# The window mask moves from TensorE's matmuls to an add by VectorE in PSUM, the weight loads change order, and the engines' stage orders are rewritten

## The diff under test

VectorE adds the mask, in float32, to the scores in PSUM before it takes the row maximum; TensorE's two mask matmuls, the bf16 mask and the bf16 identity go, and each score matmul now starts its own accumulation. The next layer's weights are loaded in the order k, q, v, with v ahead of the stage's value moves and not after them. The order of work within a stage is rewritten on TensorE, ScalarE, VectorE and GpSimd, with the ring's order to match: the attention matmuls, the row maximum's neighbours, the transposes and the scaling of the normalised q and k stand at other places, and GpSimd scales two of the four quarters one stage later.

```diff
@@ stage_fills: order of the ring
             fills += [("v", g, 0)] * tile_there(g)
-            fills += [("v", g, 1)] * tile_there(g)
-            fills += [("t", g - 1, 1)] * tile_there(g - 1)
...
             fills += [("t", g - 1, 3)] * tile_there(g - 1)
             fills += [("t", g - 1, 2)] * tile_there(g - 1)
+            fills += [(k, up, 0) for k in ("gate", "lin")] * (up is not None)
+            fills += [("t", g - 1, 1)] * tile_there(g - 1)
+            fills += [("v", g, 1)] * tile_there(g)
...
@@ sync: weights of the next layer
+                    if last_of_layer:
+
+                        sp.wait_ge(k_full, 2 * (g + 1))
+                        load_qkv(l + 1, 1, s_wk)
                         sp.wait_ge(q_full, 2 * (g + 1))
                         load_qkv(l + 1, 0, s_wq)
-                        sp.wait_ge(k_full, 2 * (g + 1))
-                        load_qkv(l + 1, 1, s_wk)
+                        sp.wait_ge(v_full, 2 * (g + 1))
+                        load_qkv(l + 1, 2, s_wv)
...
-                    if t == TILES - 1 and b == B - 1 and l + 1 < DEPTH:
-                        load_qkv(l + 1, 2, s_wv)
@@ gpsimd
+                    if tile_there(g - 1):
+                        scale_qk(g - 1, 1)
+                        scale_qk(g - 1, 0)
+                    if tile_there(g):
+                        add_terms(g, 1)
                     if tile_there(g - 2):
                         scale_p(g - 2, 0)
                         scale_p(g - 2, 1)
                     if tile_there(g):
-                        add_terms(g, 1)
                         add_terms(g, 0)
                         inverse_norms(g)
-                        scale_qk(g, 1)
                         scale_qk(g, 3)
-                        scale_qk(g, 0)
                         scale_qk(g, 2)
@@ scores
-                        for par in range(2):
-
-                            nc.tensor.matmul(sc_ps[:, par, :], ident_bf[:, :], mask_bf[:, int(t > 0), :, :],
-                                             start=True, stop=False, skip_group_check=True)
...
-                                    start=False, stop=True, skip_group_check=True)
+                                    start=True, stop=True)
@@ TensorE's stage, as it is after (added and kept lines)
                     if tile_there(g):
+                        project_k(g, 1)
                         project_k(g, 0)
                         project_v(g, 0)
                     if tile_there(g - 1):
                         transpose_qk(g - 1, 3)
                     if tile_there(g):
                         project_q(g, 1)
                     if tile_there(g - 1):
                         transpose_qk(g - 1, 2)
+                    if up is not None:
+                        ffn_up(up, 0)
                     if tile_there(g):
                         project_q(g, 0)
+                    if tile_there(g - 3):
+                        attend(g - 3, 0)
+                    if tile_there(g - 1):
+                        transpose_qk(g - 1, 1)
+                    if tile_there(g):
+                        project_v(g, 1)
...
+                    if tile_there(g - 3):
+                        attend(g - 3, 1)
+                    if tile_there(g - 1):
+                        transpose_qk(g - 1, 0)
...
+                    if tile_there(g - 1):
+                        scores(g - 1, 0)
                     if tile_there(g - 2):
                         transpose_p(g - 2, 0)
...
+                    if tile_there(g - 1):
+                        scores(g - 1, 1)
...
                     if tile_there(g - 2):
                         transpose_p(g - 2, 1)
@@ vector: row_max
                     dve.wait_ge(sc_full, g + 1)
+                    scored = sc_ps[:, :, :].rearrange("p a n -> p (a n)").rearrange("p (h k) -> p h k", k=64)
+                    has_prev = int(g % TILES > 0)
+                    nc.vector.tensor_tensor(scored, scored, mask_f[:, has_prev:has_prev + 1, :].to_broadcast([P, HEADS, 2 * WIN]), ALU.add).then_inc(sc_masked, 1)
+                    dve.wait_ge(sc_masked, g + 1)
                     nc.vector.tensor_reduce(smax[:, :], sc_ps[:, :, :].rearrange("p a n -> p (a n)").rearrange("p (h k) -> p h k", k=64), AX.X, ALU.max).then_inc(max_ready, 1)
@@ vector: the stage
                     if tile_there(g - 2):
                         row_max(g - 2)
...
                     if tile_there(g):
-                        sum_squares(g, 1)
+                        rotate(g, 1)
                     if up is not None:
                         ffn_gated(up, 0)
+                    if tile_there(g):
+                        sum_squares(g, 1)
                     if tile_there(g - 2):
                         row_sum(g - 2)
-                    if tile_there(g):
-                        rotate(g, 1)
-                    if down is not None:
-                        add_ffn(down)
...
+                    if down is not None:
+                        add_ffn(down)
+                    if out_0 is not None:
+                        add_attention(out_0, 0)
```

## The program it belongs to

```python
# DEPTH=6, HEADS=16, DIM_HEAD=64, WINDOW=32, INNER=1024
for i in range(DEPTH):
    x = attn_layer(shift_tokens(x), Wqkv[i], q_scale[i], k_scale[i], Wo[i]) + x
    x = ffn_layer(shift_tokens(x), ln_g[i], ln_b[i], W1[i], b1[i], W2[i], b2[i]) + x

def attn_layer(x, Wqkv, qs, ksc, Wo):
    q, k, v = split(x @ Wqkv)                 # 128 -> 3 x 1024
    q = l2norm(q) * qs;  k = l2norm(k) * ksc  # per head, then rotary tables
    ...
    out = local_attention(q, k, v)            # windows of 32, each with the one before it
    return out @ Wo

def local_attention(q, k, v):
    mask = (it < jb) | (it > jb + w) | (jb == -1)
    sim = einsum('bhwie,bhwje->bhwij', bq, bk2) * QK_SCALE
    sim = where(mask, -finfo.max, sim)
    return einsum('bhwij,bhwje->bhwie', softmax(sim, -1), bv2)

def ffn_layer(x, g, bln, W1, b1, W2, b2):
    a, gate = split(layernorm(x) @ W1 + b1)   # 128 -> 2 x 341
    return a * gelu(gate) @ W2 + b2
```

## The kernel as it stood

| what | value |
|---|---|
| median of 3 runs | 2058.47 us (2055.76 to 2065.01) |
| profiled execution | 2059.67 us, span 2057.6 us |
| TensorE busy | 1890.4 us (92%) |
| VectorE busy | 1348.7 us (66%) |
| ScalarE busy | 1188.7 us (58%) |
| GpSimd busy | 1201.5 us (58%) |
| granted TensorE clock, mean | 0.958 |

### One profiled run, no edit

The page is one execution under the profiler, slowest core; times in us unless marked ns, Lnnn a source line. Parts: engine busy times, 40 slices in busy tenths (PEclk is TensorE's granted clock), DMA queues, the critical chain, the costliest instruction groups (busy, mean ns, idle before and its releaser), DMA issues. The chain is left out here.

```text
span 2057.6 us, 71282 instructions
## 1 busy us (share of the span) xinstructions
PE 1890.4 (92%) x30632; PEld 1191.6 (58%) x30632; DVE 1348.7 (66%) x1564; ACT 1188.7 (58%) x2030; POOL 1201.5 (58%) x1291
## 2 busy tenths in 40 slices
PE   5867999899999899998999998999989999986898
PEld 5734666565666466665656664666656566653444
DVE  5646777677777577776677775777766777742533
ACT  4425666466766666664667656666746676553333
POOL 0118777667776677776677766777766777630000
PEclk9979999999999999999999999999999999997888
DMA  1023222222222322223222222222232222201000
GB/s 46 0 86 74 69 63 64 82 62 73 72 61 64 79 70 73 62 64 82 64 72 72 62 63 78 71 72 61 66 83 62 73 72 62 64 20 46 6 5 11
DMA packets 84770, 125.11 MB, mean 61 GB/s; under 512 B 26208, under 2 KB 31976, under 8 KB 84336
## 3 DMA queue, kind: packets, MB, share of 16 engines
q1 hardware_dynamic: 84464, 120.64, 23.2%
HBM read 21.98 MB, written 1.05 MB: 11 GB/s over the span
## 5 line engine op out<-in xcount | busy, mean ns | idle before, releaser
L318 POOL TENSOR_TENSOR qkn<-t 128x1024 f32<-128x1024 f32 x192 | 452.5, 2357 | 258.7 <-DVE t L715 251.5
L309 POOL TENSOR_TENSOR qkn<-qkn,rn 128x512 f32<-128x512 f32 x384 | 392.5, 1052 | 14.6 <-POOL rn L303 1.3
L711 DVE TENSOR_TENSOR t<-qk_ps,rot 128x1024 f32<-128x1024 f32 x192 | 229.1, 1193 | 110.7 <-ACT sq L585 109.6
L326 POOL TENSOR_TENSOR pn<-pexp,rden 128x512 f32<-128x512 f32 x192 | 196.2, 1043 | 171.6 <-DVE rden L699 171.6
L585 ACT ACTIVATE sq<-qk_ps 128x1024 f32<-128x1024 f32 x192 | 196.7, 1025 | 147.9 <-PE qk_ps L383 125.2
L447 PEld LDWEIGHTS sc_ps<-prT,v_win 64*64 64x64 f32 x12288 | 199.8, 136 | 126.0 <-issue 125.8
L725 DVE TENSOR_REDUCE sums<-sq 128x16 f32<-128x1024 f32 x192 | 233.1, 1214 | 43.2 <-ACT sq L585 37.5
L578 ACT COPY prT<-ring 128x512 f32<-128x512 f32 x192 | 112.2, 584 | 243.2 <-PE ring L431 243.2
L398 PE MATMUL ring<-ident,qkn 128*128 128x128 f32 x1536 | 228.0, 282 | 23.2 <-POOL qkn L309 18.7
L715 DVE TENSOR_TENSOR t<-qk_ps,rot 128x1024 f32<-128x1024 f32 x192 | 232.9, 1213 | 0.0
L447 PE MATMUL sc_ps<-prT,v_win 64*64 64x32 f32 x12288 | 221.2, 221 | 7.8 <-DVE pr L687 6.4
(11 more groups left out here) (238 smaller groups left out, 2836.6 us busy)
## 6 DMA issues: line engine op xcount, KB each, us to landing
v_win<-v_tok SPq DMA_DIRECT2D x1488, 64.0 KB, 2.0
wqkv<-in_w_qkv SPq DMA_DIRECT2D x18, 512.0 KB, 4.1
wo<-in_w_o SPq DMA_DIRECT2D x6, 512.0 KB, 3.9
w<-in_w SPq DMA_DIRECT2D x6, 341.0 KB, 3.3
w<-in_w SPq DMA_DIRECT2D x6, 192.0 KB, 3.0
r_xtok<-in_x SPq DMA_DIRECT2D x4, 256.0 KB, 3.5
amask<-in_att_mask SPq DMA_DIRECT2D x1, 1024.0 KB
out_x<-xo SPq DMA_DIRECT2D x4, 256.0 KB, 2.3
```

The costliest lines, as they stand in the source:

```text
L309: nc.gpsimd.tensor_tensor(by_head(quarter(qkn, f)), by_head(quarter(qkn, f)), rn[:, 8 * f:8 * (f + 1)].unsqueeze(2).to_broadcast([P, 8, DH ...
L318: nc.gpsimd.tensor_tensor(half(qkn, k), half(t1, k), half(t2, k), ALU.add).then_inc((q_added, k_added)[k], 1)
L711: nc.vector.tensor_tensor(by_head(half(t1, k)), by_head(of), rot[:, l % 2, 2 * k, s:s + 1, :].to_broadcast([P, HEADS, DH]), ALU.mult).then ...
```

## On the chip

The kernel now needs 4.0% less time.

The changed kernel takes 1977.78 us (median of 4 runs, 1973.52 to 1981.07) against 2059.75 us for the kernel before in the same comparison. The ratio is 0.9599, with a 95% interval of 0.9568 to 0.9631.

What follows compares the result with a forecast made beforehand. The prediction took TensorE to set the pace: from 2058 us, 97 us come off (57 us mask matmuls, about 40 us weight waits) and 12 us of new waits are added, giving 1973 us, range 1945 to 2015 us.

Steps and rivals of the forecast that it cites:

- the waits for weights at the five layer changes: TensorE's waits on k and v, 43.5 us in all; about 40 us expected to go with the new load order.
- the mask's move: Mask matmuls leave TensorE's stream: 57 us of busy time for all 192 expected to come off.
- an allowance of 12: 12 us of new TensorE waits at the attention matmuls and transposes, because VectorE's pass lengthens the way there.
- VectorE's pass: Mask add over 128x1024 in PSUM: 1.19 us per tile, 115 us in all, with VectorE staying off the pace.
- a mere condition: The other engines' new orders must feed TensorE in time for the savings to shorten the kernel.
- The prediction's rival: New orders' VectorE-GpSimd-ring cycle outlasts TensorE's stage: 1.2 us in 96 stages, 115 us, giving 2076 us; slower by over 0.5%: 0.08.

## Looking back

### Why the prediction held in its total, and where its terms were off

The prediction was 1973 us (1945 to 2015) and the kernel took 1977.8 us. The direction and the size were right: with the new orders TensorE set the pace, busy 1531 of 1580 us, and work and waits taken from it came off the time. But three of its terms were mis-sized and one gain was left out. That the total came out within 5 us is partly luck: 9 us more from the loads and 14 us from the orders, which were in no term, stood against 19 us less from the mask and 6 us more on VectorE.

**The main cause is the order of the weight loads.** Loading k first and v ahead of the value moves, with the mask on TensorE and the old stage orders, brought the kernel from 2059.9 to 2011.2 us, 48.7 of about 82 us; putting only the old load order back in the changed kernel cost 46.3 us. The prediction gave it 40 us, nearly the whole length of the waits for weights at the five layer changes. The waits did go, from 43.5 to 3.4 us, but each wait for v, 5.7 to 6.7 us long, had cost more than its length: after 6.68 us without work TensorE's granted clock was 0.50, and the four v matmuls took 3.78 us and not 1.88 us. At the other four layer changes the same group took 3.62 to 3.78 us; five times about 1.9 us is the missing 9 us.

**In the new orders the mask's move was worth 19 us net, not 57 less an allowance of 12.** With the mask put back on TensorE in the changed kernel the time was 1997.1 us; with no mask at all it was 1959.4 us; with the mask on VectorE 1977.8 us. The step that failed was to take the mask matmuls at the 57 us for which they are busy. They cost 37.7 us, good to a few us as the runs of one kernel spread by 4 to 8 us. In the traces the next matmul often starts before the recorded end of the last, so busy times overlap: a pair that is busy 0.59 us delays what follows by only 0.43 us (3.98 against 3.55 us from the output projection's start to the scores' start, with and without the mask), 41 us for 96 tiles. The Trainium skill, page "Trainium Kernel Development and Optimization", section "Performance Expectations", says of the distance to the best possible time that matmul busy time is "a bad metric for how close a kernel is to roofline, because matmuls are pipelined". The trace agrees for the price of one pair too: 41 us by starts against 57 us by busy time. The Trainium skill's page "TensorE: Matmul & The Clock Gate", section "Part 2: What happens when you issue a matmul", gives about 216 ns between back-to-back matmuls of 512 columns at full clock; two of those, an estimate from that page, are 0.43 us. The trace agrees, with 0.43 us at a granted clock of 1.00.

**VectorE's pass was not free.** The allowance for new waits was 12 us; the pass costs 18.4 us. The largest part lies where the prediction did not look: the matmul that opens the feed-forward block waits for the layer norm, which VectorE does behind the row maximum. That wait was 18.3 us, and 3.9 us without the pass. The attention matmuls and the transposes of q and k, where the allowance was put, waited less than before: 3.4 us after 6.4, and 9.6 us after 18.7. Adding the mask a second time, by one more pass of the same length, cost 47.5 us, 2.6 times the first: the first pass had used up part of the room in VectorE's stage.

**The stage orders were treated as a mere condition, and the mask's move depends on them for its sign.** With the mask on VectorE and the new loads but the old orders, the kernel took 2062.5 us, a ratio of 0.9999 to the kernel before. The prediction's rival was a cycle through VectorE, GpSimd and the ring of PSUM banks, longer than TensorE's stage, in the rewritten orders. It does not hold there, but a way through VectorE of that kind does in the old orders: the attention matmuls waited for the row maximum in 94 stages, 0.72 us each, 67.8 us in all. Against the new loads alone (2011.2 us) the mask's move in the old orders costs 51 us; in the new orders it brings 19 us. The longer wait for the maximum (67.8 against 6.5 us) less the mask's 41 us explains 20 of the 51 us; the other 31 us are not explained. So the move and the orders have to be priced together. The orders bring a little by themselves as well: with the new loads and the mask on TensorE the old orders took 2011.2 us and the new ones 1997.1 us. These 14 us were in no term. They do not come from waits: TensorE's idle time in the network is 54.7 and 54.0 us in the two traces. The same matmuls follow each other more closely in the new orders: from start to start, idle time left out, those of the attention take 5.7 us less and the transposes of q and k 5.1 us less. Which change of order does this stays open.

Changed one after the other, the parts are -48.7 for the loads, -14 for the orders, -37.7 for the mask off TensorE and +18.4 for VectorE's pass. They make the measured -82 us, as they must, since each is the difference of two runs in a row. The prediction's terms were -40, 0, -57 and +12. In another sequence the split is another: with the mask moved after the loads but before the orders, the move is +51 us and the orders are -85 us.

### What to carry to other kernels

Price an instruction that leaves a matmul stream by what it delays, the time from the start of the matmul before it to the start of the one after it, less the same time where it is absent, and not by its busy time; and price a long wait of TensorE by the wait and by the slower matmuls that may follow it. Work moved to an engine with much idle time is cheap only if the stage order leaves room on the way that it lengthens: look for the consumers behind that engine, in the less frequent stages too. Put a load that the next stage needs ahead of transfers that are needed later, where one engine issues both in program order: here the v load, behind the value moves, was issued 10.7 us after those of q and k.

### What the runs showed of the hardware that was not expected

After TensorE's wait of 6.68 us on v the granted clock was 0.50, and four matmuls took 1.9 us longer; after its wait of 1.93 us on k at the same layer change four matmuls took 1.98 us, as in other stages. The length of the wait alone does not tell which it will be: with the new loads alone, one wait of 2.40 us on v was left, and the four matmuls after it took 3.56 us.

VectorE adds in place in PSUM at nearly the price of a product that leaves PSUM: 1233 ns against 1194 ns for 128x1024 elements.

TensorE sometimes stopped in the middle of the 64 score matmuls with no wait that the trace shows: once, for 0.6 us, in the kernel before, 12 times for 11.5 us after, 19 times for 23.7 us with the doubled pass, and 8 times for 7.9 us without the pass. So 3.6 of the 18.4 us that the pass costs lie in these stops. If all of TensorE's records in the trace (matmuls, weight loads and those of its sequencer) are counted in order, each of these stops stands at a multiple of 256 plus 215 or 216. After the change and with the doubled pass, each also ends 1.2 to 1.6 us after the end of a transfer of 16384 bytes on the queue that the profile calls instruction, which moved 238 of them in the changed kernel (packets, MB, share of 16 engines):

```profile
q8 instruction: 238, 3.90, 0.9%
```

This points to TensorE standing still for its next block of instructions. No run was made to test it, and why the stops grow with VectorE's pass stays open.
